# Eight running maxima ahead of the first wait for a shift, and a latent norm spread between maxima

**Profiler page.** One profiled execution on the slowest core, in us unless ns is written; L12 is line 12 of the kernel. 1 busy time (PEld: TensorE's weight loads), 2 busy tenths in 40 slices (PEclk: granted clock), 3 DMA queues, 4 the chain that ended last, 5 costly groups with the idle time before them and its releaser, 6 DMA issues.

```text
span 404.5 us, 5989 instructions; the slowest of 8 cores (394.2 to 404.5 us)
## 1 busy us (share of the span) xinstructions
PE 350.3 (87%) x2267; PEld 201.9 (50%) x2267; DVE 260.7 (64%) x733; ACT 164.9 (41%) x331; POOL 44.5 (11%) x35
## 2 busy tenths in 40 slices
PE   0879779799779297999999989989999999989993
PEld 0235447457445143453434433432567867858963
DVE  0298958977744947799999991424155472455566
ACT  1487661014001226555554647948522024205150
POOL 8525232016000202000000000000000000000000
PEclk9969999897769779999999999988999999999997
DMA  6920000016480353400000000000000000000000
GB/s 179 315 83 0 2 1 2 0 41 172 139 222 1 117 118 117 120 1 2 3 1 2 1 2 1 2 2 2 2 0 2 0 2 0 2 1 2 0 2 26
DMA packets 12075, 17.02 MB, mean 42 GB/s; under 512 B 1040, under 2 KB 10896, under 8 KB 11664
## 3 DMA queue, kind: packets, MB, share of 16 engines
q1 hardware_dynamic: 11904, 16.17, 14.1%
q10 hardware_dynamic: 144, 0.48, 0.4%
HBM read 11.60 MB, written 4.98 MB: 41 GB/s over the span
## 4 chain that ended last, share of the span: by engine, by line
PE 62%; DVE 23%; DMA 5%; ACT 4%; issue 4%; POOL 1%; SPq 0%; DVEq 0%; ACTq 0%
DVE neg L1190 12%; PE front_psum L683 7%; PE front_psum L1505 7%; PE front_psum L1514 7%; PE front_psum L707 6%; PE front_psum L461 5%; PE front_psum L629 5%; PE front_psum L467 2%; DVE shared L1029 2%; DMA mamba_in_constants<-in_mamba_in 2%; DMA k_parts<-xbc 2%; DMA kst<-k_parts 1%; ACT shared L904 1%; PE front_psum L474 1%; PE front_psum L711 1%
## 5 line engine op out<-in xcount | busy, mean ns | idle before, releaser
L904 ACT ACTIVATE shared<-front_psum 128x512 f32<-128x512 f32 (+3 forms) x192 | 81.7, 497 | 64.4 <-PE front_psum L711 45.8
L1190 DVE TENSOR_REDUCE neg<-front_psum 128x1 f32<-128x512 f32 (+3 forms) x152 | 92.5, 655 | 23.9 <-PE front_psum L632 21.1
L683 PE MATMUL front_psum<-shared,vst 128*32 128x512 f32 (+3 forms) x384 | 41.8, 508 | 0.0
L629 PE MATMUL front_psum<-kst,late_queries 128*128 128x512 bf16 (+3 forms) x128 | 37.7, 343 | 1.2 <-DVE neg L1190 0.6
L461 PE MATMUL front_psum<-latent_bf_constants 128*128 128x384 bf16 x187 | 36.7, 346 | 0.0
L707 PE MATMUL front_psum<-late_queries,kst 128*128 128x512 bf16 (+3 forms) x128 | 34.9, 356 | 0.9
L629 PE MATMUL front_psum<-kst,qst 128*128 128x128 bf16 (+3 forms) x64 | 19.4, 346 | 13.5 <-DVE neg L1190 8.3
L1505 PEld LDWEIGHTS front_psum<-moe_late_constants,qst 128*128 128x128 f32 x256 | 29.4, 192 | 2.9 <-issue 2.7
L1505 PE MATMUL front_psum<-moe_late_constants,qst 128*128 128x128 f32 x256 | 29.8, 275 | 0.0
L1514 PE MATMUL front_psum<-ta,moe_constants 128*128 128x512 f32 x64 | 29.8, 596 | 0.0
L632 PE MATMUL front_psum<-latent_bf_constants 128*128 128x128 bf16 x128 | 26.1, 231 | 0.0
(11 more groups left out here) (388 smaller groups left out, 546.0 us busy)
## 6 DMA issues: line engine op xcount, KB each, us to landing
q_parts<-xbc SPq DMA_DIRECT2D x6, 384.0 KB, 2.6
k_parts<-xbc SPq DMA_DIRECT2D x6, 384.0 KB, 4.7
kst<-k_parts SPq DMA_DIRECT2D x4, 432.0 KB
latent_constants<-in_latent SPq DMA_DIRECT2D x1, 1377.5 KB, 13.5
moe_constants<-in_moe SPq DMA_DIRECT2D x1, 1358.5 KB, 16.2
moe_late_constants<-in_moe_late SPq DMA_DIRECT2D x1, 1024.0 KB, 13.1
qst<-q_parts SPq DMA_DIRECT2D x2, 432.0 KB
late_queries<-q_parts SPq DMA_DIRECT2D x2, 432.0 KB
```

The costliest lines, as they stand in the source:

```text
L629: last = nc.tensor.matmul(out, qst[hf][:, e, pair, t * P:(t + 1) * P], kst[:, e, pair, part * 512:part * 512 + width], start=True, stop=no ...
L683: last = nc.tensor.matmul(ps[32 * c:32 * c + 32, ACC, q0:512], vst[:, j, 4 * g + c, :], pt[:, u % 2, c, q0:512], start=(j == 0), stop=(m = ...
L904: nc.scalar.activation(pt[:, u % 2, c, q0:512], ps[:, bank, q0:512], ACT.Exp, scale=float(AD) ** -0.5).then_inc(exp_done, 1)
L1190: nc.vector.tensor_reduce(neg[:, n % 2, part, at:at + (heads - 1) * G + 1:G], ps[:, max_uses[u][0], 0:heads * width].rearrange("p (c w) -> ...
```

**Timings so far.**

| what | us |
|---|---|
| median of 3 runs (409.5 to 417.14) | 409.6 |
| the profiled execution's own time | 406.44 |
| span of its slowest core, core 7 (the others 394.2 to 401.4) | 404.5 |
| TensorE busy, share of the span | 350.3, 87% |
| VectorE busy | 260.7, 64% |
| ScalarE busy | 164.9, 41% |
| the maxima (line 1190), 152 of them | 92.5 |
| chain that ended last: TensorE, VectorE | 62%, 23% of the span |

**Task.**

```python
y = y * silu(z)
y = y * rsqrt(mean(y * y, axis=-1, keepdims=True) + EPS) * rms_w     # the sums of squares
out = y @ W_out
...
def mla_attention(x, Wq, Wdkv, Wuk, Wuv, Wo, ln_g, ln_b):            # 16 heads of 8
    q = (x @ Wq.T).reshape(b, t, N_HEADS, HEAD_DIM).transpose(0, 2, 1, 3)
    latent = layernorm(x @ Wdkv.T, ln_g, ln_b)                       # the latent norm, 64 wide
    k = (latent @ Wuk.T).reshape(b, t, N_HEADS, HEAD_DIM).transpose(0, 2, 1, 3)
    v = (latent @ Wuv.T).reshape(b, t, N_HEADS, HEAD_DIM).transpose(0, 2, 1, 3)
    q = apply_rope(q)
    k = apply_rope(k)
    scores = jnp.einsum('bhqd,bhkd->bhqk', q, k) / np.sqrt(HEAD_DIM)
    scores = jnp.where(causal, scores, -jnp.inf)
    attn = softmax(scores, axis=-1)                                  # needs each row's maximum
    out = jnp.einsum('bhqk,bhkd->bhqd', attn, v).transpose(0, 2, 1, 3).reshape(b, t, D_MODEL)
    return out @ Wo.T
```

**Change tried.** Eight items of the list of later maxima (all of unit 1) are issued by TensorE between the turn of the first shift and its wait for that shift's placement, with three pieces of half 1's setup among them: the transposes ahead of the first, the latent ahead of the fifth, the query projection ahead of the eighth. On VectorE the twelve steps of half 1's latent norm and query rotation move from behind the first three maxima of the list to between the sixth and the thirteenth. On the DMA queue the second shift is placed ahead of the stores and loads of half 1's queries. There are 14 more fillers in the scan's second chunk and two more ahead of the latent's transposes, and the sums of squares are computed into 64 equal columns instead of 32.

```diff
-        ssp = [ps[:, k, 0:G * P // 4].rearrange("p (b c) -> p b c", b=G) for k in (1, 3)]
+        ssp = [ps[:, k, 0:G * P // 2].rearrange("p (b c) -> p b c", b=G) for k in (1, 3)]
...
-        schedule, now, free, issued = [], 0, 0, 0
+        schedule, now, free, issued = [-1] * EARLY, 0, 0, EARLY
...
-                            last = nc.tensor.matmul(ssp[i][:, b, :], sq[:, k, b * P:(b + 1) * P], ones[:, 0:P // 4],
+                            last = nc.tensor.matmul(ssp[i][:, b, :], sq[:, k, b * P:(b + 1) * P], ones[:, 0:P // 2],
                                                     start=(k == 0), stop=(k == ZB - 1))
...
                 turn(0)
-                for _ in range(3):
-                    next(side)
-                weave(follow(*(exponentials(n) for n in range(LAST))), (side, PE_SETUP1), (later_maxima(), schedule))
+                ahead = later_maxima()
+                for k in range(EARLY):
+                    if k in PE_FRONT1:
+                        next(side)
+                    next(ahead)
+                weave(follow(*(exponentials(n) for n in range(LAST))), (side, PE_SETUP1), (ahead, schedule))
                 finish(side)
...
 PE_SETUP1 = (3, 5, 8)
+EARLY, PE_FRONT1 = 8, (0, 4, 7)
...
-DVE_SETUP1 = [0, 0, 0, 0, 1, 1, 1, 1, 2, 2, 2, 2]
-SP_AT = (1, 2)
+DVE_SETUP1 = [5, 6, 7, 8, 9, 9, 10, 10, 11, 11, 12, 12]
+SP_AT = (2, 2)
...
-WARM_SCAN, WARM_LATENT, WARM_KEYS, WARM_MAXIMA, WARM_TURN = (8, 24, 8), 24, 4, (26, 2), 12
+WARM_SCAN, WARM_LATENT, WARM_KEYS, WARM_MAXIMA, WARM_TURN = (8, 38, 8), 26, 4, (26, 2), 12
```

**After the run.**

| | before | changed |
|---|---|---|
| median (lowest to highest), us | 409.55 (409.18 to 417.14) | 416.27 (413.94 to 417.0) |
| profiled execution: its own time / span of its slowest core, us | 406.44 / 404.5 | 416.98 / 415.1 |
| TensorE, VectorE, ScalarE busy on that core, us | 350.3, 260.7, 164.9 | 373.9, 262.5, 165.1 |

A forecast was written before the change was run, and what follows sets the result against it. It took TensorE and VectorE as both nearly full from 165 to 240 us, with room in half 0's attention before. Sum: 409.6 - 3.5 (maxima) - 1.5 (fillers) + 0.5 (wider sums) = 405.1; predicted 405.0 us, range 400.5 to 409.5.

The forecast's parts named there:

- a fuller VectorE as time gained: Behind half 0's first shift: eight maxima put into VectorE's 4.87 us of idle time would gain 3.5 us.
- the rival: Half 0's attention: first exponentials 3 us late, latent norm later, TensorE-limited later stretch returns nothing: 412.5 us; no separate chance.
- The second term: In the scan: fourteen more fillers, 2.3 us, fit TensorE's 2.66 us wait; the held clock returns about 1.5 us.

**Why the prediction was wrong.**

A difference within 2% was held likeliest, as a gain to 405.0 us; 416.27 us against 409.55 was measured, 1.6% slower (0.9% to 2.4%) and outside the range of 400.5 to 409.5.

**The main cause.** Attention runs in two halves of the tokens, with four units (groups of heads) each. In most executions of either kernel some cores are granted 0.81 of TensorE's clock until about 178 us. On these the change cost 5.5 us on average (405.2 to 410.7 us), and such a core ended last in 12 of the 14 executions of the changed kernel. About 3.1 us of it is the fillers, matmuls without a use that keep TensorE busy through a wait. In the scan the 24 old ones take 4.72 us at 0.81 and end 0.02 us before the work behind them starts; 38 take 7.48 us, so the 2.76 us that were added are all overrun. Two more ahead of the latent's transposes add 0.40 us (4.83 to 5.23 us). From the first sums of squares to half 0's key projection 33.8 became 36.9 us.

The new order, with eight maxima of the second unit pulled ahead of the first exponentials, adds 1.4 to 3.3 us: from the turn of the first shift (TensorE's transpose of the first unit's maxima) to half 1's first exponentials these cores took 75.2 to 75.5 us before and 76.9 to 78.5 after (the fillers alone left it at 75.0 to 75.7). It goes with the time at half clock, a granted 0.50, in that stretch: before, 6.8 to 10.2 us; after, 13.7 us on the cores that took 76.9 to 77.0 us, 17.1 on those that took 77.3 to 77.5, and 20.5 on those that took 78.2 to 78.5. The first maxima gave up to 1.3 us back there (11.7 to 12.6 us became 10.4 to 12.5). Each part alone had a longer median than the kernel before: with the fillers and wider sums of squares alone it took 412.05 us (without an interval), with the order alone 411.06 us (1.0092 times the kernel before, 1.0026 to 1.0158), with both 416.27 us, against 409.2 to 409.55 us.

**The step that failed first: a fuller VectorE as time gained.** The prediction found VectorE idle for 4.87 us behind the first shift, put maxima there, and counted 3.5 us gained, as "VectorE's maxima are what the later stretch needs". The hole was filled. But with this order alone full-clock cores took 3.4 us more (401.7 against 398.3 us). From the turn to half 1's first exponentials the two of eight cores that had no second stretch at half clock took 72.1 us, as before (71.4 to 72.2), and the six that had one 74.4 to 76.6: at best the move brought nothing. For the later stretch is TensorE's: on a core at full clock in both executions, the stretch from the second unit's exponentials to half 1's first took 38.3 us with TensorE busy 36.58 before, and 36.8 us with TensorE busy 34.36 after, although VectorE had 4.63 us less to do. It gave back 1.5 us, less than the 2.22 us of TensorE's own work that left it, and the earlier stretch, from the turn, had grown by 1.3. TensorE's idle time in the 42 us behind the turn went from 10.80 to 10.55 us there: it was moved, not removed. The profile of before said so, in numbers that the prediction quoted: TensorE 72.88 of 75 us busy. VectorE's 71.14 beside it made two engines look equally limiting; with both near full, taking load from one of them is worth little until the other is shown to wait for it.

**A mechanism forecast rightly, but given to the rival.** That the first exponentials would start 3 us late was expected, and they did: 7.6 us behind the turn instead of 4.8. The prediction's strongest case for a slower kernel was built on this, with a latent norm that ends later and a later stretch, limited by TensorE, that gives nothing back; it came to 412.5 us. The time came out beyond that, and the link was not the latent norm: with the norm pulled forward, half 1's latent was ready 13.6 us behind the turn and its transposes still ran at 19.1 (17.1 with the change, 17.6 before). They stand in TensorE's queue behind 14 maxima instead of 8, each of which may wait for VectorE to free a bank. That the number of maxima is what holds them is argued and not shown, as no run changed it alone.

**The second term: its total right at full clock, by other terms, and wrong in what it left out.** The 14 fillers in the scan were expected to fit the wait, hold the clock and bring 1.5 us, less 0.5 for wider sums of squares. On cores at full clock they fitted, the clock held, and 1.0 us came off that stretch (33.3 to 32.3). That the total agrees is in part luck: the sums took 1.73 instead of 1.71 us on a full-clock core, so the 0.5 us was not there, and the fillers brought about 1.1 us instead of 1.5. Two things were left out. It was worked out from a core at full clock, while the time is set by cores at 0.81, where a filler takes 7.48 / 38 = 0.197 us instead of 6.18 / 38 = 0.163 and the wait is already full. And with the clock held, the fillers ahead of the first maxima also ended earlier: TensorE then stood 5.95 us instead of 0.88 for the keys' DMA, the half clock came down on the first maxima instead of on fillers, and these took 11.4 us instead of 9.4 on that core (11.4 to 11.8 instead of 9.4 to 12.0, mean 10.4, on all full-clock cores). The gain of 1.0 us was gone there.

**Half clock is handed on.** With 30 more fillers ahead of the first maxima these were back at 9.4 us and full clock on three cores, and on the one of them that was followed the stretch from the turn to the second unit's exponentials took 39.6 us at a granted clock of 0.73, against 35.1 us at 0.90 on a full-clock core of the changed kernel; the kernel took 411.07 us (1.0106, 0.9994 to 1.0218). With the new order alone six of eight cores had a second stretch at half clock behind the first exponentials, and took 37.6 to 39.4 us there where the others took 35.2. In the kernel before every full-clock core had 10.2 us at half clock between the turn and half 1's first exponentials; in the changed one most had 6.8 us, and one 20 us. The page "TensorE: Matmul & The Clock Gate" of the Trainium skill, section "HAM oscillation — how this bites in real kernels", tells of waits inside a kernel that let the clock fall again and again; these traces agree, with the half clock at 106.7 to 113.5 us on the core that stood from 102.9 to 108.9 us for the keys' DMA.

**What stays open.** On two cores of the profiled execution, the one that ended last among them, and on three cores in two other traces with the new order, the last third had about 17 us more at half clock (on the last core from 375.2 to 392.3 us, with TensorE busy throughout) and the time from half 1's first exponentials to the end was 212.5 us instead of 204.2. None of the traces of the kernel before, of the fillers alone, of the order alone or of the 30 more fillers shows it, beyond 6.8 us on one core of the kernel before. But the mean clocks suggest that the kernel before has it too: of its 72 cores at 0.81 six had 0.884 to 0.888 and took 409.6 to 413.2 us, and of the 34 of the changed kernel five had 0.880 to 0.884 and took 414.3 to 418.8 us. Without these cores the means are 404.5 and 409.8 us, so the main cause does not rest on them; whether the change makes the stretch more frequent was not settled. It may be part of why both parts together cost more (6.3 to 6.7 us by the medians) than their sum (2.85 + 1.86 = 4.71 us). The place of the second shift ahead of the stores of half 1's queries was not tried alone, nor were fewer than eight maxima; on core 3 of the changed kernel TensorE waits 0.4 us for a shift's placement.

**What to carry to other kernels.**

Before work is moved into an engine's hole, look at which engine limits the stretch that the work leaves: where TensorE is busy 37 of 38 us, 4.6 us less of VectorE's work gave 1.5. Size fillers for the slowest clock that the ending core is granted, since an overrun lies on the path in full there: the same added fillers were worth -1.0 us at full clock and +3.1 at 0.81. And follow a held clock to the next wait: fillers that end sooner ahead of a DMA leave TensorE idle longer (5.95 us instead of 0.88 here), and the half clock falls on the work behind it.

**What the hardware showed that was not expected.**

The 0.81 of full clock comes to cores in pairs, not to whole dies: cores 0, 1, 6 and 7 in one execution, 0, 1, 4 and 5 in another, while their neighbours stood at 1.00. It began at some 20 us and ended at about 178 us of the span, in work of every kind, and was as common with the kernel before (72 of 208 core records) as with the changed one (34 of 112). In the kernel before such a core took 405.2 - 398.3 = 6.9 us longer. The section "Seeing it yourself" of "TensorE: Matmul & The Clock Gate" in the Trainium skill tells of a peak-current limiter that takes the whole die to 13/16 of the clock while the load lasts. The level agrees (0.81 granted; 0.163 / 0.197 = 0.83 by the fillers' times). The reach and the end differ here: two cores of a die had it while the other two stood at 1.00, and at about 178 us they were back at 1.00, with TensorE busy 90% of the 415.1 us of the changed kernel's slowest core.
